# The degree's maximum moved from GpSimd to VectorE, layer two's one-block pieces turned by a summing matrix, and the order of layer one rewritten

### Which function is being tuned?

```python
Ws = 0.5 * (W + jnp.swapaxes(W, -1, -2))
A = jax.nn.sigmoid(U @ U.T)
K = Ws * A[None, :, :]
deg = jnp.maximum(K.sum(axis=-1), 1e-12)
d = jax.lax.rsqrt(deg)
K = K * d[:, :, None] * d[:, None, :]
x1 = _layernorm(x + w_scale * jnp.einsum('bnm,bmc->bnc', K, x))     # layer one

A2 = W + jnp.eye(N)
out = jnp.einsum('bij,bjd->bid', A2, x1) / jnp.sum(A2, axis=2, keepdims=True)
out = jnp.where(jnp.isnan(out), 0, out)
return _layernorm(x1 + out)                                         # layer two
```

### What does the change do?

The maximum of the degree with 1e-12 goes from GpSimd to VectorE, behind the sum that it belongs to, with a semaphore between the two; GpSimd begins with the power. A constant matrix `turner` (128 x 130: twice an identity of 64 columns with one more column that holds minus the sum of channels 1 to 63) is built once by VectorE. For the two one-block pieces of layer two TensorE's transpose becomes two plain matmuls with this matrix as the moving operand, whose result has the last channel in it; VectorE then does a reciprocal and one multiplication there, instead of a reciprocal, a sum and two multiplications. The order lists of layer one are rewritten on all four engines. Which gates run as two half tiles follows from the list: a gate whose last step before it, other gates aside, is a product.

```diff
@@ -194,48 +194,48 @@
 
 
 PE_ORDER = """
-    move0 stat0 move3 move1 strip0 move2 gate0 gate1 strip1 gate2 gate3 gate4 stat1 strip2 gate5 turn0.2 gate6
-    gate7 strip3 gate8 gate9 turn0.1 strip4 gate10 gate11 stat2 strip5 gate12 gate13 gate14 turn1.2 strip6
-    prod0.1 turn0.8 turn0.5 stat3 gate15 strip7 gate16 turn0.6 gate17 gate18 strip8 prod0.0 turn0.7 gate19
-    gate20 turn0.3 strip9 strip10 prod1.0 strip11 gate21 own2 turn1.4 gate22 strip12 prod1.1 turn1.6 gate23
-    strip13 gate24 turn1.5 gate25 turn1.7 strip14 turn1.3 gate26 turn0.4 gate27 strip15 turn1.8 gate28 strip16
-    strip17 gate29 prod2.1 prod2.0 prod3.0 turn2.3 strip18 gate30 strip19 turn3.4 prod3.1 strip20 own3 turn2.8
-    turn2.4 turn2.7 strip21 gate31 turn2.6 strip22 turn2.5 strip23 prod4.0 strip24 own4 strip25 prod4.1 prod5.1
-    strip26 gate32 turn3.6 turn3.5 strip27 prod5.0 turn3.8 turn3.7 strip28 strip29 prod6.1 gate33 prod7.1
-    turn4.7 own5 strip30 turn4.5 turn4.6 strip31 turn5.6 gate34 strip32 strip33 prod6.0 gate35 prod8.0 prod8.1
-    prod7.0 prod9.0 own6 turn4.8 turn5.8 gate36 turn5.7 turn6.7 gate37 strip38 prod10.0 gate38 prod9.1 prod10.1
-    gate39 own7 turn6.8 turn7.8 strip39 own8 prod11.1 prod12.0 prod11.0 prod13.0 prod14.0 prod15.0 prod12.1 y0.0
-    y0.1 prod15.1 prod13.1 prod14.1 layer0.0 layer1.0 y1.0 y1.1 layer2.0 layer3.0 layer0.1 layer1.1 layer4.0
-    layer5.0 layer2.1 layer6.0 layer7.0 layer8.0 layer9.0 layer10.0 layer11.0 layer12.0 layer13.0 layer14.0
-    layer15.0 layer3.1 layer4.1 layer5.1 out0 layer6.1 layer7.1 layer8.1 layer9.1 layer10.1 layer11.1 layer12.1
-    layer13.1 layer14.1 layer15.1 layer0.2 layer1.2 layer2.2 layer3.2 out1 layer4.2 layer5.2 layer6.2 layer7.2
-    layer8.2 layer9.2 layer10.2 layer11.2 layer12.2 layer13.2 layer14.2 layer15.2 layer0.3 layer1.3 layer2.3
-    layer3.3 layer4.3 layer5.3 out2 layer6.3 layer7.3 layer8.3 layer9.3 layer10.3 layer11.3 layer12.3 layer13.3
-    layer14.3 layer15.3 out3
+    move0 stat0 move3 strip0 gate0 move1 move2 gate1 strip1 gate2 gate3 strip2 gate4 gate5 turn0.2 gate6 strip3
+    gate7 gate8 gate9 strip4 gate10 turn0.1 gate11 strip5 gate12 turn1.2 gate13 strip6 prod0.1 turn0.5 stat1
+    gate14 stat2 turn0.7 gate15 strip7 turn0.8 gate16 gate17 strip8 prod0.0 gate18 strip9 turn0.3 stat3 turn0.6
+    strip10 gate19 own2 gate20 strip11 prod1.0 turn1.3 gate21 strip12 turn1.4 prod1.1 gate22 gate23 turn1.6
+    strip13 turn1.8 turn1.7 gate24 turn0.4 strip14 gate25 gate26 gate27 strip15 turn1.5 gate28 gate29 strip16
+    strip17 prod2.0 prod2.1 prod3.0 own3 strip18 prod3.1 gate30 strip19 turn2.6 gate31 turn2.3 strip20 turn2.5
+    turn3.4 turn2.7 strip21 turn2.4 turn2.8 strip22 strip23 prod4.1 prod4.0 own4 strip24 strip25 prod5.1 prod5.0
+    strip26 turn3.6 gate32 turn3.7 strip27 turn3.5 turn3.8 gate33 strip28 strip29 prod6.0 prod6.1 prod7.1
+    strip30 own5 turn4.5 turn4.7 strip31 turn5.6 strip32 turn4.6 strip33 turn4.8 prod7.0 gate34 prod8.1 prod9.1
+    gate35 prod8.0 prod9.0 own6 turn6.8 turn6.7 turn5.8 gate36 gate37 turn5.7 strip38 prod10.0 prod11.0 gate38
+    prod11.1 strip39 gate39 own7 turn7.8 own8 prod10.1 prod12.0 prod13.0 prod14.0 prod15.0 prod12.1 y0.0 y0.1
+    prod13.1 prod14.1 prod15.1 layer0.0 layer1.0 y1.0 y1.1 layer2.0 layer3.0 layer0.1 layer1.1 layer4.0 layer5.0
+    layer2.1 layer6.0 layer7.0 layer8.0 layer9.0 layer10.0 layer11.0 layer12.0 layer13.0 layer14.0 layer15.0
+    layer3.1 layer4.1 layer5.1 out0 layer6.1 layer7.1 layer8.1 layer9.1 layer10.1 layer11.1 layer12.1 layer13.1
+    layer14.1 layer15.1 layer0.2 layer1.2 layer2.2 layer3.2 out1 layer4.2 layer5.2 layer6.2 layer7.2 layer8.2
+    layer9.2 layer10.2 layer11.2 layer12.2 layer13.2 layer14.2 layer15.2 layer0.3 layer1.3 layer2.3 layer3.3
+    layer4.3 layer5.3 out2 layer6.3 layer7.3 layer8.3 layer9.3 layer10.3 layer11.3 layer12.3 layer13.3 layer14.3
+    layer15.3 out3
 """
...
 DVE_ORDER = """
-    move0 stat0 move3 strip0 move1 k0 move2 strip1 k1 stat1 strip2 k2 strip3 k3 strip4 degree0 k4 stat2 strip5
-    k5 strip6 k6 stat3 strip7 k7 strip8 degree1 k8 strip9 k9 strip10 k10 strip11 k11 strip12 k12 strip13 k13
-    strip14 k14 degree2 strip15 k15 degree3 strip16 k16 strip17 k17 strip18 strip19 k18 k19 strip20 k20 degree4
-    strip21 k21 strip22 k22 strip23 degree5 k23 strip24 strip25 k24 k25 strip26 k26 degree6 strip27 k27 degree7
-    strip28 k28 strip29 k29 strip30 k30 degree8 strip31 k31 strip32 degree9 strip33 k32 strip34 k33 k34 strip35
-    degree10 k35 degree11 strip36 strip37 k36 k37 degree12 strip38 k38 degree13 strip39 k39 degree14 degree15
-    center0 scale0 center1 scale1 center2 center3 scale2 scale3 center4 scale4 center5 center6 scale5 center7
-    scale6 scale7 norm0 last0 norm1 last1 norm2 last2 norm3 last3
+    move0 stat0 move3 strip0 move1 move2 k0 strip1 k1 strip2 k2 strip3 k3 strip4 degree0 k4 strip5 k5 strip6 k6
+    stat1 stat2 strip7 k7 strip8 degree1 k8 strip9 k9 stat3 strip10 k10 strip11 k11 strip12 k12 strip13 k13
+    strip14 k14 degree2 strip15 k15 degree3 strip16 k16 strip17 strip18 k17 k18 strip19 k19 strip20 k20 degree4
+    strip21 k21 strip22 strip23 degree5 k22 k23 strip24 strip25 k24 k25 strip26 k26 degree6 strip27 k27 degree7
+    strip28 strip29 k28 k29 strip30 k30 strip31 degree8 k31 strip32 degree9 k32 strip33 strip34 k33 strip35 k34
+    degree10 k35 degree11 strip36 strip37 k36 strip38 k37 degree12 k38 degree13 strip39 degree14 k39 degree15
+    center0 scale0 center1 scale1 center2 center3 scale2 center4 scale3 center5 scale4 center6 center7 scale5
+    scale6 scale7 turner0 norm0 last0 norm1 last1 norm2 last2 norm3 last3
 """
 POOL_ORDER = """
-    z0 diagonal0 z1 z2 diagonal1 z3 diagonal2 z4 diagonal3 diagonal4 z5 diagonal5 diagonal6 z6 diagonal7 z7
-    diagonal8 diagonal9 z8 z9 diagonal10 diagonal11 z10 z11 diagonal12 z12 z13 z14 z15 diagonal13 diagonal14
-    first0 ones0 diagonal15 first1 first2 first3 first4 first5 first6 first7
+    diagonal0 z0 diagonal1 z1 z2 diagonal2 z3 z4 z5 diagonal3 diagonal4 z6 diagonal5 z7 diagonal6 diagonal7
+    diagonal8 z8 z9 diagonal9 diagonal10 z10 diagonal11 z11 z12 z13 z14 z15 ones0 diagonal12 diagonal13
+    diagonal14 first0 diagonal15 first1 first2 first3 first4 first5 first6 first7
 """
 
 def steps(order):
@@ -309,7 +309,6 @@
 
 TURNED_APART = (2, 3)
 
-Z_STEPS = 2
 LN1_BLOCKS = 2
 LN1_PARTS = [(c, q, q + LN1_BLOCKS) for c in range(NC_) for q in range(0, G, LN1_BLOCKS)]
 LN1_STEPS = 3 * LN1_BLOCKS + 1
@@ -317,10 +316,13 @@
 PIECES = [(0, 0, G), (1, 0, 2), (1, 2, 3), (1, 3, G)]
 
 
+SUMMED = [n for n, (_, q0, q1) in enumerate(PIECES) if q1 - q0 == 1]
+
+
 def ln2_steps(piece):
 
     _, q0, q1 = piece
-    return 7 + 2 * 2 * (q1 - q0)
+    return (5 if PIECES.index(piece) in SUMMED else 7) + 2 * 2 * (q1 - q0)
 
 
 U_PARTS = [(0, G), (G, NB)]
@@ -346,6 +348,7 @@
         z_sb = sb("z_sb", [P, NB, C])
         ident = sb("ident", [P, P])
         ones = sb("ones", [P, 32])
+        turner = sb("turner", [P, 2 * Z1])
         row_parts = sb("row_parts", [P, NB, SLOTS])
         deg = sb("deg", [P, NB])
         d_sb = sb("d_sb", [P, NB])
@@ -417,6 +420,7 @@
         split_kept = sem("split_kept")
         kt_ready = sem("kt_ready")
         kt_kept = sem("kt_kept")
+        deg_summed = sem("deg_summed")
         deg_ready = sem("deg_ready")
         z_step = sem("z_step")
         z_ready = sem("z_ready")
@@ -435,6 +439,7 @@
         yn2_ready = sem("yn2_ready")
         ln2_step = sem("ln2_step")
         std2_ready = sem("std2_ready")
+        turner_made = sem("turner_made")
         rstd2_ready = sem("rstd2_ready")
         x2_ready = sem("x2_ready")
 
@@ -623,6 +628,14 @@
         def pe_y2_turned(pe, n):
             pair, q0, q1 = PIECES[n]
             pe_wait(pe, y2_out, n + 1)
+            if n in SUMMED:
+                pe_wait(pe, turner_made, 5)
+                for h in range(2):
+                    t = pe.matmul(yn2_bank[n][C * h:C * (h + 1), 0:2 * Z1],
+                                  y2_sb[:, pair, q0 * P + C * h:q0 * P + C * (h + 1)], turner[:, :],
+                                  start=True, stop=True, tile_position=(0, C * h))
+                t.then_inc(yn2_ready, 1)
+                return
             for q in range(q0, q1):
                 t = pe.transpose(yn2_bank[n][:, (q - q0) * P:(q - q0 + 1) * P], y2_sb[:, pair, q * P:(q + 1) * P],
                                  ident[:, :])
@@ -706,8 +719,7 @@
 
         def act_root(act, n):
             piece = PIECES[n]
-            _, q0, q1 = piece
-            act.wait_ge(ln2_step, sum(ln2_steps(p) for p in PIECES[:n]) + 6 + 4 * (q1 - q0))
+            act.wait_ge(ln2_step, sum(ln2_steps(p) for p in PIECES[:n + 1]) - 1)
             act.activation(of_piece(std, piece), of_piece(mean_var, piece)[:, :, 1], ACT.Sqrt,
                            bias=eps_ln[:, 0:1]).then_inc(std2_ready, 1)
 
@@ -814,7 +826,10 @@
             v.wait_ge(k_ready, LAST_STRIP[m] + 1)
             if turned_for(m):
```

(57 more changed lines are left out.)

### What does the profiler show before the change?

One profiled execution on the slowest core, in us unless ns is written; L12 is line 12 of the kernel. 1 busy time (PEld: TensorE's weight loads), 2 busy tenths in 40 slices (PEclk: granted clock), 3 DMA queues, 4 the chain that ended last, 5 costly groups with the idle time before them and its releaser, 6 DMA issues.

```text
span 116.1 us, 2437 instructions; the slowest of 8 cores (114.9 to 116.1 us)
## 1 busy us (share of the span) xinstructions
PE 104.4 (90%) x795; PEld 64.4 (56%) x795; DVE 84.5 (73%) x306; ACT 53.8 (46%) x218; POOL 31.0 (27%) x79
## 2 busy tenths in 40 slices
PE   5945879999979999999999999999999999999910
PEld 4732544745653776467752835333566666679800
DVE  1599999869998498976899095127787801999982
ACT  5363798887790869265591878022400002010110
POOL 2000004030045006617248637814424400000000
PEclk9999999999999999999999999999999999999995
DMA  1999899999999999999981500500000000002100
GB/s 61 186 241 293 222 343 313 342 359 308 289 347 285 304 341 340 301 303 347 332 292 69 181 0 0 181 6 0 0 0 3 0 6 0 0 0 92 49 23 23
DMA packets 8220, 19.68 MB, mean 170 GB/s; under 512 B 1040, under 2 KB 2320, under 8 KB 8208
## 3 DMA queue, kind: packets, MB, share of 16 engines
q1 hardware_dynamic: 8064, 19.47, 53.7%
q10 hardware_dynamic: 144, 0.07, 0.2%
HBM read 19.01 MB, written 0.52 MB: 168 GB/s over the span
## 4 chain that ended last, share of the span: by engine, by line
PE 66%; DMA 15%; SPq 13%; DVE 2%; issue 1%; ACT 0%; DVEq 0%
PE acc L576 22%; PE acc L617 18%; DMA v_sb<-in_v 15%; SPq L972 12%; PE banks L594 8%; PE banks L554 7%; PE banks L617 6%; PE banks L627 1%; PE banks L569 1%; SPq L979 1%; PE banks L604 1%; PE banks L587 1%; PE banks L566 0%; SPq L968 0%; DVE k_sb L880 0%
## 5 line engine op out<-in xcount | busy, mean ns | idle before, releaser
L576 PE MATMUL acc<-k_sb,z_sb 128*64 128x512 f32 x128 | 30.9, 603 | 0.0
L688 ACT ACTIVATE k_sb<-banks 128x256 f32<-128x256 f32 (+1 forms) x71 | 23.9, 362 | 5.8 <-PE banks L594 5.5
L792 DVE TENSOR_TENSOR banks<-v_sb,banks 128x512 f32<-128x512 f32 (+3 forms) x36 | 21.7, 607 | 6.4 <-PE banks L554 6.1
L667 ACT ACTIVATE k_sb<-banks 128x512 f32<-128x512 f32 (+3 forms) x36 | 18.2, 549 | 9.6 <-PE banks L569 5.6
L804 DVE SCALAR_TENSOR_TENSOR k_sb<-banks,k_sb 128x512 f32<-128x512 f32 (+3 forms) x36 | 21.6, 604 | 1.1 <-ACT k_sb L667 0.2
L617 PE MATMUL acc<-v_sb,u_both 128*64 128x256 f32 (+1 forms) x184 | 21.4, 390 | 0.0
L554 PE MATMUL banks<-ident,v_sb 128*128 128x128 f32 x121 | 18.9, 277 | 0.7 <-DMA v_sb<-in_v 0.6
L594 PE MATMUL banks<-ident,k_sb 128*128 128x128 f32 x113 | 17.2, 276 | 0.3 <-DVE k_sb L804 0.3
L617 PEld LDWEIGHTS acc<-v_sb,u_both 128*64 128x64 f32 x184 | 12.9, 137 | 7.7 <-issue 0.9
L554 PEld LDWEIGHTS banks<-ident,v_sb 128*128 128x128 f32 x121 | 13.8, 140 | 5.8 <-DMA v_sb<-in_v 2.4
L594 PEld LDWEIGHTS banks<-ident,k_sb 128*128 128x128 f32 x113 | 13.0, 141 | 6.6 <-DVE k_sb L804 5.4
(11 more groups left out here) (66 smaller groups left out, 96.0 us busy)
## 6 DMA issues: line engine op xcount, KB each, us to landing
v_sb<-in_v SPq DMA_DIRECT2D x21, 512.0 KB, 16.2
v_sb<-in_v SPq DMA_DIRECT2D x20, 256.0 KB, 8.5
k_sb<-in_w SPq DMA_DIRECT2D x2, 512.0 KB, 10.7
k_sb<-in_x SPq DMA_DIRECT2D x1, 512.0 KB, 3.5
v_sb<-in_v SPq DMA_DIRECT2D x2, 128.0 KB, 6.4
z_sb<-in_x SPq DMA_DIRECT2D x2, 128.0 KB, 11.3
z_sb<-in_x SPq DMA_DIRECT2D x1, 256.0 KB, 19.0
out_x<-k_sb SPq DMA_DIRECT2D x1, 256.0 KB, 4.0
```

The lines of the kernel that those rows point to most:

```text
L576: mm = pe.matmul(acc[C * h:C * (h + 1), pair, :], z_sb[:, place(m), :], k_row(m, 2 * pair + h), start=(m == 0), stop=True, skip_group_chec ...
L667: act.activation(strip(m, c), bank, ACT.Sigmoid).then_inc(gate_ready, 1)
L688: act.activation(dst, src, ACT.Copy, accum_out=row_parts[:, place(q), turned_slot(g):turned_slot(g) + 1]).then_inc(kt_kept, 1)
L792: v.tensor_tensor(out, rows, other, ALU.add).then_inc(s_ready, 1)
```

### How long did it take before?

| | before |
|---|---|
| time, median of 3 runs | 118.06 us (117.98 to 118.12) |
| the profiled execution's own time | 117.82 us |
| its span on the slowest core | 116.1 us (the cores: 114.9 to 116.1) |
| TensorE matmul (PE) busy | 104.4 us, 90% |
| VectorE (DVE) busy | 84.5 us, 73% |
| ScalarE (ACT) busy | 53.8 us, 46% |
| GpSimd (POOL) busy | 31.0 us, 27% |
| granted TensorE clock of the slowest core, mean | 0.989 |
| HBM | 19.01 MB read, mean 168 GB/s |

### What was predicted before the run?

The prediction took the kernel as bound by TensorE, with only the last 5 us a chain of VectorE. Its terms, -0.16 - 0.15 - 0.12 + 0.05 = -0.38 us, gave 117.7 us, range 117.0 to 118.5 us.

### Faster or slower?

Run time went up by 0.58%.

| | before | after |
|---|---|---|
| time, median of 20 runs each on the same chip | 118.10 us | 118.83 us |
| ratio, with its 95% interval | | 1.0058 (1.0041 to 1.0074) |
| span of the slowest core in the profiled execution | 116.1 us | 117.0 us |
| time of the profiled execution minus that span | 1.72 us | 2.08 us |
| VectorE busy / GpSimd busy | 84.5 / 31.0 us | 87.0 / 27.4 us |

What follows compares the result with a forecast made beforehand.

Steps and rivals of the forecast that it cites:

- the 16 maxima on VectorE: Short VectorE instructions of about 0.2 us each with their wait; idle time and later room were to absorb them, no net cost.
- TensorE has no gap behind the load: From the load at 34.3 us TensorE was said to run without a gap to layer two's last piece.
- a gate moved ahead of the strips that wait for the load: Gate 29 goes before strips 16 and 17, where TensorE was idle, and leaves the path: 0.16 us less.
- one run of products less: Behind the load, 13 runs of products instead of 14, each entry costing some 0.15 us: 0.15 us less.
- the four or so maxima in its full stretch: Between 13 and 34.3 us, 0.8 us of added VectorE work, most of it taken by idle time before the load.
- strongest counter-case: TensorE waits about 0.8 us for VectorE in the full stretch and the last degree: 118.5 us; chance of slower 0.21.
- The work ahead of the load: What TensorE can do before the load lands; one gate moved there was to leave the path, 0.16 us less.
- The last chain: Last 5 us, a chain of VectorE: 0.12 us less there, perhaps 0.05 us more for matmuls replacing the transpose.
- VectorE's part: In the last piece, reciprocal to first addition falls from 0.65 to 0.53 us: 0.12 us less.
- the two matmuls: In the last piece they replace the transpose and may take 0.05 us more.

### Why was the prediction wrong?

The change made the kernel slower: 118.83 us against 118.10 us, ratio 1.0058 (1.0041 to 1.0074), where 117.7 us, a gain of 0.38 us, had been forecast.

**The largest single cause is the 16 maxima on VectorE, which the forecast put at nothing, and it lies outside the traced span.** The forecast asked only whether VectorE had idle time for them. But the time is the slowest core's span plus a part outside it, for which there was no term. That part was 1.74 us in the kernel before and 2.10 us in the changed one: 0.36 us, about half of the loss. It comes with the number of VectorE's instructions: with 16 idle memsets (instructions that fill an unused column) added to the kernel before, and nothing else, the part went from 1.75 to 2.10 us and the ratio to 1.0043 (1.0007 to 1.0079); with the new semaphore between sum and maximum taken out of the changed kernel it stayed at 2.10 us; with the maximum back on GpSimd it was 1.70 us. Whether it is spent before the first or after the last traced instruction, and whether it grows in a step or evenly, stays open. The Trainium skill, in "Runtime: NRT & Kernel Launch", section "Instruction fetch mechanics", says that instructions come in blocks of 256 and that crossing from one to the next is mostly hidden; no run here shows whether such a crossing is what costs 0.36 us.

**That TensorE has no gap behind the load, so that what it no longer does comes off the time: true of the kernel before, wrong for the new order.** The forecast took 0.16 us for a gate moved ahead of the strips that wait for the load (strips 16 and 17), and 0.15 us for one run of products less, off the stretch from strip 16 to the first turning of layer one's result y. (Behind strip 16 the lists have 13 and 12 runs, not 14 and 13; the difference is the same.) The shortest such stretch of a core was 42.67 us before; it was 42.87 us after, where these two terms alone would give 42.36. The shortest is taken because three cores of the kernel before waited 0.33 to 0.56 us for a load in it; with them the mean is 42.89 us in both kernels. The products stand closer behind their degrees, and a product needs z, the x of its block row scaled by the degree. At block row 7, on core 1, three products of 0.86 us in a run take 3 x 0.86 + 0.15 = 2.73 us elsewhere; there they took 2.10 + 1.01 = 3.11 us (from 53.29 to 55.39 to 56.40 us), with an idle wait for z in between: 0.38 us, and all eight cores show this wait. At row 4 the three transposes ahead of the products take 0.58 us to the first product (44.14 to 44.72 us) instead of some 0.42, and the chain goes through z: 0.16 us. Together 0.54 us, against 0.51 us to be explained. That these waits are the cause is read from the trace and not shown by a run; a kernel that put these products later took 43.69 us for the stretch at least, as TensorE then waited for ScalarE to empty a bank and for VectorE, so it neither confirms nor refutes the price.

**That VectorE's idle time takes most of the four or so maxima in its full stretch, and that later there is room: right inside the span.** A degree now keeps VectorE 0.20 us longer, as forecast: from the sum to the next addition 0.08 us before (51.41 to 51.49), 0.28 us after (53.92 to 54.20). With the old orders and the summing matrix, the maximum on VectorE took the ratio from 0.9983 (0.9953 to 1.0013) to 1.0017 (0.9991 to 1.0044). Of that 0.0034, about 0.40 us with intervals that overlap, 0.36 us is the part outside the span. So inside the span of the old orders it was nearly free, as forecast. With the new orders it even helps: GpSimd spends 0.94 us on a block row without the maximum and 1.27 us with it, and with the maximum back on GpSimd the new orders took the ratio to 1.0114 (1.0075 to 1.0152), with 44.14 us from strip 16 to the first turning of y instead of 42.89. The forecast's strongest counter-case, TensorE waiting 0.8 us for VectorE and for the last degree, 118.5 us, named the right kind of wait but the wrong place: the waits came at rows 4 and 7, some 0.54 us. Its time was nearer to the measured one, still too short, and without the part outside the span.

**The work ahead of the load: moved, not gained.** Before, TensorE's wait for loads lay between strips 6 and 16 (0.48 us, mean of the cores) and little ahead of them (0.15 us). After, 0.90 us of it lie ahead of strip 6 and 0.12 us behind, and from strip 6 to strip 16 most cores take the same 15.73 us, where one core did it in 15.10 us before, and one in 14.86 us in another kernel with the old start. Strip 16 did not begin earlier: on average of the cores at 33.59 to 34.25 us in the five profiled kernels with the old start, at 33.98 to 34.30 us in the six with the new one (two of these with small changes). A core whose early load is late seems to have no idle time left to catch up in: the profiled execution's slowest core waited 2.3 us for loads. This is read from the traces and not shown by a run; putting two postponed steps back ahead of strips 5 and 6 did not shorten the stretch (15.66 us at least) and gave 1.0041 (1.0012 to 1.0070), so what the new start costs by itself isn't settled. With only the start new the ratio was 1.0036 (1.0000 to 1.0073), with only the rest new 1.0035 (1.0010 to 1.0060), with neither 1.0017.

**The last chain: gain right in sign, but one of its terms was mis-sized and the largest was missing.** VectorE's part shrank from 0.65 to 0.53 us, exactly the forecast's 0.12. But the two matmuls delayed the last reciprocal by 0.12 us more than the transpose had, not 0.05: from the start of ScalarE's copy to the reciprocal 0.82 us after (111.43 to 112.25) and 0.70 us before (110.57 to 111.27). That cancels. The measured 0.18 us (33.96 to 33.78 us from the second turning of y to the end) comes from the one-block piece before it: from that piece's turning to ScalarE's last copy it takes 2.45 us (108.98 to 111.43) instead of 2.64 us (107.93 to 110.57). The turning itself is 0.04 us shorter, and the same 40 matmuls behind it 0.15 us (2.21 instead of 2.36). Since the turning now runs in the 64-column tiles of its neighbours, TensorE changes its tile shape twice less there, which is the likely cause; no run changes the shape alone. The Trainium skill, "TensorEngine Tiling (Array Packing)", section "Key Properties", says that a change of tiling mode drains TensorE; the trace agrees in kind, and its 0.15 us here is the size of the cost of entering a run of products, which are in the 64-column shape too.

The account, against 118.10 us: outside the span +0.36; the last chain -0.18; the stretch from strip 16 to the second turning of y about +0.15 (42.87 against 42.67 us for the first part, 5.03 against 5.08 us for the second). That leaves some 0.35 us of the 0.7 ahead of strip 16 and in the scatter of the slowest core. Many executions point to the new orders: on one chip the slowest core's span was on average 116.34 us with maximum and matrix in the old orders, 116.72 us with the new order up to strip 15 only (0.38 us more, give or take 0.41) and 116.66 us with the new order behind it only (0.32, give or take 0.27). How the rest divides between the two halves stays open.

### What carries over to other kernels?

Before counting a short instruction on an idle engine as free, compare the time with the traced span: two kernels can differ by 0.36 us without a trace of it inside. An order that lets the bound engine work earlier is worth what the producers behind it allow; for each moved consumer read when its input is ready, not only what its engine saves. And an operation in its neighbours' tile shape may save more by the changes of shape that fall away than by its own duration: here 0.15 against 0.04 us, if the shape is the cause.

### What did the runs show of the hardware?

- 16 more VectorE instructions (306 to 322 in the trace) added 0.35 us outside the traced span, though each is 0.06 us long and waits for no semaphore; one more (307) added nothing that can be seen. In the changed kernel it was the same while GpSimd had 16 fewer, so it is not the number of instructions of all engines.
- An instruction on one element per partition that depends on the one before it, 0.15 us by its row, keeps VectorE 0.20 us (0.28 against 0.08 us from the sum to the next addition).
- With the same order up to that point, the mean time at which the cores reached strip 16 moved from 33.59 to 34.16 us between two executions, while the stretch from the second turning of y to the end differed by at most 0.1 us between the cores of either kernel. So a point behind the loads has to be compared over many runs, and that last stretch can be read from one.
